# Summing five units of the first key block in five PSUM banks between the shift's modulation blocks, and running the later modulation blocks five steps later

## The edit

The matmuls of the first five units of key block 0 are taken out of the steps and put in four quarters. Each quarter adds four channel chunks to five sums, which stay in banks 2 to 6, and stands behind the next shift block's product (the last two quarters both behind the last block). Steps 0 to 4 then have no projection of their own. Key block 0 is loaded ahead of modulation blocks 4 to 7, and key block 1 ahead of block 8. The 16 row blocks run after steps 6, 9, ..., 51 in place of 1, 4, ..., 46.

```diff
--- before.py
+++ after.py
@@ -139,7 +139,14 @@
 
 MODS = [4, 5, 6, 7, 0, 1, 2, 3, 8, 9, 10, 11, 20, 21, 22, 23] + list(range(12, 20))
 
-MOD_STEP = {1 + 3 * _i: 8 + _i for _i in range(16)}
+MOD_STEP = {6 + 3 * _i: 8 + _i for _i in range(16)}
+
+EARLY = 5
+
+
+def proj_bank(p):
+
+    return 2 + p if p < EARLY else p % 2
 
 
 SCORES = {}
@@ -666,14 +673,15 @@
             g.dma_start(gwtb, dram["gwt"]).then_inc(const_pool, 16)
             g.dma_start(trib, dram["tri"]).then_inc(const_pool, 16)
             g.dma_start(rowsA[0:1, :], dram["bv"]).then_inc(const_pool, 16)
-            for i in range(2, 8):
+            for i in range(2, 4):
                 load_mod(g, i)
             g.wait_ge(ln_tr, 8)
             load_blk(g, 0)
-            load_mod(g, 8)
+            for i in range(4, 8):
+                load_mod(g, i)
             g.wait_ge(ln_tr, 16)
             load_blk(g, 1)
-            for i in (9, 10, 11):
+            for i in (8, 9, 10, 11):
                 load_mod(g, i)
             g.wait_ge(u_mm, 8)
             load_blk(g, 2)
@@ -886,9 +894,9 @@
             w, ld, nth = blk_at[c]
             if u == 0:
                 t.wait_ge(ld, 16 * nth)
-            if p == 0:
-                t.wait_ge(col_v, col_ops(7))
-            if p >= 2:
+            if p < EARLY + 2:
+                t.wait_ge(col_v, col_ops(8))
+            else:
                 t.wait_ge(u_ev, p - 1)
             is_v = c in (4, 5)
             for ic in range(NIC):
@@ -898,9 +906,6 @@
                 else:
                     lhs = w[:, ic * 512 + (u // 2) * 128:ic * 512 + (u // 2) * 128 + 128]
                     rhs = hT[:, ic * 1024 + (u % 2) * 512:ic * 1024 + (u % 2) * 512 + 512]
-                if p == 0 and ic % 4 == 0:
-                    t.wait_ge(aff_a, ic // 2 + 2)
-                    t.wait_ge(aff_v, ic // 2 + 2)
                 ins = t.matmul(P[p % 2], lhs, rhs, start=(ic == 0), stop=(not is_v and ic == NIC - 1))
                 if ic in (4, 9):
                     pe_pending(t, p, ic // 5)
@@ -909,6 +914,21 @@
                                start=False, stop=True)
             ins.then_inc(u_mm, 1)
             pe_pending(t, p, 2)
+
+        def pe_early(t, q):
+
+            w, ld, nth = blk_at[0]
+            t.wait_ge(ld, 16 * nth)
+            t.wait_ge(aff_a, 2 * q + 2)
+            t.wait_ge(aff_v, 2 * q + 2)
+            for u in range(EARLY):
+                for ic in range(4 * q, 4 * q + 4):
+                    ins = t.matmul(P[proj_bank(u)],
+                                   w[:, ic * 512 + (u // 2) * 128:ic * 512 + (u // 2) * 128 + 128],
+                                   hT[:, ic * 1024 + (u % 2) * 512:ic * 1024 + (u % 2) * 512 + 512],
+                                   start=(ic == 0), stop=(ic == NIC - 1))
+                if q == 3:
+                    ins.then_inc(u_mm, 1)
 
         def pe_norm2(t, n):
             u, b = n % 4, n // 4
@@ -1030,16 +1050,20 @@
             pe_mod_col(t, 0)
             for i in range(5, 8):
                 pe_ln(t, i)
-            for i in range(1, 8):
+            for i in range(1, 5):
                 pe_mod_col(t, i)
+            for q in range(4):
+                if q < 3:
+                    pe_mod_col(t, 5 + q)
+                pe_early(t, q)
             t.wait_ge(const_pool, 16 * 9)
             t.wait_ge(const_v, 12)
             for p in range(LAST):
                 if qk_unit(p - 6) is not None:
                     pe_inv(t, qk_unit(p - 6))
-                if p < STEPS:
+                if EARLY <= p < STEPS:
                     pe_proj(t, p)
-                elif p < STEPS + 32:
+                elif STEPS <= p < STEPS + 32:
                     pe_wo(t, p - STEPS)
                 if qk_unit(p - 1) is not None:
                     pe_norm2(t, qk_unit(p - 1))
@@ -1224,7 +1248,7 @@
             if n >= 2:
                 s.wait_ge(u_q, 2 * n - 2)
             col = bkc[:, n // 2:n // 2 + 1] if n < 16 else bqc[:, n // 2 - 8:n // 2 - 7]
-            s.activation(qb[n % 2], P[p % 2], AF.Identity, bias=col).then_inc(u_ev, 1)
+            s.activation(qb[n % 2], P[proj_bank(p)], AF.Identity, bias=col).then_inc(u_ev, 1)
             s.wait_ge(u_ev, p + 1)
             if n >= 2:
                 s.wait_ge(n2_mm, n - 1)
```

## The computation

```python
mod = (silu(c) @ wmod).reshape(4, 6, 1, 2048)
sa, ca, ga, sb, cb, gb = mod[:, 0], ..., mod[:, 5]
h = layernorm(x) * (1 + ca) + sa
x = x + ga * attention(h, Wq, bq, Wk, bk, Wv, bv, Wo, bo, R)    # ga, gb clamped away from 0
h = layernorm(x) * (1 + cb) + sb
x = x + gb * moe(h)                                             # 8 experts, top 2, and a shared one
# attention: q, k, v = h @ W.T + b; q, k are rotated, divided by their norm, multiplied by R;
# sin and cos of that are the features; kv = sum over heads of k feature x v; out = q feature x kv
```

## Baseline

| what | value |
|---|---|
| median of 3 runs | 1864.01 us (1857.72 to 1913.73) |
| the profiled execution, its own time | 1873.17 us |
| its span on the slowest core (core 7) | 1871.6 us |
| spans of the eight cores | 1830.9 to 1871.6 us |
| PE busy | 1383.1 us, 74% of the span |
| chain of waits that ends last | PE 40%, DMA 38%, DVE 7% |
| chain: DMA of modulation blocks (AW<-wmod) | 5% of the span |
| chain: projection matmuls (L904) | 9% |

### Profiler output for the unedited kernel

The page is one execution under the profiler, slowest core; times in us unless marked ns, Lnnn a source line. Parts: engine busy times, 40 slices in busy tenths (PEclk is TensorE's granted clock), DMA queues, the critical chain, the costliest instruction groups (busy, mean ns, idle before and its releaser), DMA issues.

```text
span 1871.6 us, 26554 instructions; the slowest of 8 cores (1830.9 to 1871.6 us)
## 1 busy us (share of the span) xinstructions
PE 1383.1 (74%) x7818; PEld 728.4 (39%) x7818; DVE 587.1 (31%) x1086; ACT 406.1 (22%) x680; POOL 289.2 (15%) x375
## 2 busy tenths in 40 slices
PE   3447898999768987499686987898889674635380
PEld 3212333333233433244345765666656431212130
DVE  4422576630455467400251101011010111221433
ACT  3212354531444233100233111121111200000000
POOL 1000000000001256120301110111101100121133
PEclk8767899999989999699887999999999887767695
DMA  9999999988977345897768688988889699999987
GB/s 220 175 170 170 168 184 170 163 145 164 90 96 174 96 146 188 182 191 122 191 237 188 103 135 135 167 135 137 142 136 171 170 183 212 213 239 194 286 250 243
DMA packets 82717, 321.98 MB, mean 172 GB/s; under 512 B 18544, under 2 KB 18800, under 8 KB 68096
## 3 DMA queue, kind: packets, MB, share of 16 engines
q0 software_dynamic: 41248, 223.51, 68.6%
q1 hardware_dynamic: 32128, 80.00, 14.7%
q10 hardware_dynamic: 9216, 16.78, 3.1%
HBM read 454.05 MB, written 60.85 MB: 275 GB/s over the span
## 4 chain that ended last, share of the span: by engine, by line
PE 40%; DMA 38%; DVE 7%; issue 7%; another core or an unknown queue 3%; POOL 2%; ACT 2%; SPq 1%; DVEq 0%; ACTq 0%; POOLq 0%
DMA ring<-wup 12%; PE pb L1114 11%; PE pb L904 9%; PE pb L990 6%; DMA AW<-wmod 5%; DMA yd<-RS 5%; PE pb L952 3%; DMA AW<-yd,posI 3%; PE pb L844 3%; DMA w2r<-wdn 2%; DMA RS<-xin 2%; PE pb L1149 2%; DMA x1e<-R 2%; DMA AW<-sw3i 2%
## 5 line engine op out<-in xcount | busy, mean ns | idle before, releaser
L1114 PE MATMUL pb<-ring,RS 128*128 x2048 | 287.8, 274 | 54.9 <-DMA ring<-wup 31.5
L1114 PEld LDWEIGHTS pb<-ring,RS 128*128 128x128 bf16 x2048 | 198.9, 97 | 134.0 <-issue 91.5
L1149 PE MATMUL pb<-w2r,R 128*128 x512 | 129.5, 417 | 125.0 <-DMA w2r<-wdn 82.3
L1114 PE MATMUL pb<-ring,AW 128*128 x896 | 131.6, 274 | 9.4 <-DVE rowsA L1710 7.6
L1149 PEld LDWEIGHTS pb<-w2r,R 128*128 128x128 bf16 x512 | 53.5, 105 | 200.3 <-issue 150.8
L904 PE MATMUL pb<-R,RS 128*128 128x512 bf16 x512 | 123.6, 398 | 6.7 <-DMA RS<-wkt 6.7
L739 POOL DMA_DIRECT2D ring<-wup x128 | 67.9, 538 | 365.1 <-PE pb L1114 361.8
L1723 DVE TENSOR_TENSOR RS<-pb,AW 128x512 f32<-128x512 f32 x92 | 60.1, 685 | 199.9 <-DMA AW<-dmod 107.0
L990 PE MATMUL pb<-RS,AW 128*128 128x512 bf16 x512 | 113.7, 385 | 9.8 <-DMA AW<-sw1i 8.9
L1114 PEld LDWEIGHTS pb<-ring,AW 128*128 128x128 bf16 x896 | 87.2, 97 | 35.3 <-issue 16.3
L767 POOL DMA_INDIRECT AW<-yd,posI x64 | 63.6, 994 | 227.0 <-DMA yd<-RS 99.9
(11 more groups left out here) (225 smaller groups left out, 1758.1 us busy)
## 6 DMA issues: line engine op xcount, KB each, us to landing
ring<-wup POOLq DMA_DIRECT2D x128, 512.0 KB, 22.9
AW<-wmod POOLq DMA_DIRECT2D x24, 2048.0 KB, 23.1
w2r<-wdn POOLq DMA_DIRECT2D x27, 1024.0 KB, 40.6
yd<-RS SPq DMA_DIRECT2D x92, 256.0 KB
RS<-xin SPq DMA_DIRECT2D x8, 1024.0 KB, 24.5
R<-x1d SPq DMA_DIRECT2D x8, 1024.0 KB, 6.0
x1e<-R SPq DMA_DIRECT2D x8, 1024.0 KB, 5.2
AW<-x1e ACTq DMA_DIRECT2D x32, 256.0 KB
```

Source lines behind the costliest of these rows:

```text
L1114: ins = t.matmul(P[up_bank(m, i)][:, (i % 2) * 256:(i % 2) * 256 + 256], hg[b][:, k * 128:(k + 1) * 128], ring[k][:, bass.ds(off[b], 256)] ...
L1149: ins = t.matmul(P[n % 8], hb[b][:, k * 128:(k + 1) * 128], w2r[(8 * p + k) % NDN][:, bass.ds(off[b], 512)], start=(k == 0), stop=(k == 7))
```

## Forecast, written ahead of the run

Loads were taken to bound the kernel up to the first key units, PE after that. Step 5 24 us earlier, less 7 us for two later row blocks, gave 1864 - 17 = 1847 us, range 1833 to 1864.

## On the chip

Change in run time: +0.74%.

| what | before | after |
|---|---|---|
| median of 22 runs each | 1864.57 us | 1877.88 us |
| ratio of the two | | 1.0074, 95% interval 1.0053 to 1.0096 |
| step 5 starts (core 7) | 195.32 us | 172.05 us |
| step 48 starts (core 7) | 460.14 us | 442.45 us |
| longest wait of PE for the inverse (core 7) | 4.9 us | 36.3 us |

The change made the kernel slower by 0.7%, about 13 us.

What follows compares the result with a forecast made beforehand.

Steps and rivals of the forecast that it cites:

- Step 5 at about 171 us: Start of step 5, summed from the last shift block landing at 153.4 us: about 171 instead of 195.32 us, 24 us earlier.
- 3 us of wait for the evictions: Before step 5, the five evictions bunch up; an estimated 3 us of wait.
- The net of 17 us: Whole kernel: step 5 starts 24 us earlier, row blocks 8 and 9 give 7 us back; net 17 us.
- the kind of new wait that the range had room for: Load queue with nearly no room, steps earlier than their blocks: loads may become late, several us of new waits allowed.
- the 7 us: Row blocks 8 and 9, moved from before step 5 to where PE is the limit: 3.61 us each, 7 us back.
- Later loads are released by PE's progress, and the rest should shift with it: Everything after the early steps: shifts with PE's lead, so 1864 - 17 = 1847 us.
- The rival, two loads that hold up the reordering of the values: Last query and first output block loads beside the values' DRAM reordering hold up scores: 25 us, 1872 us; no separate chance.

## Looking back

### Why the prediction was wrong

The forecast was 1847 us, 17 us below before; measured were 1877.88 us against 1864.57, 13 us above.

**The main cause is the order of SyncE's queue.** With the row blocks five steps later, the last two run at steps 48 and 51, and their row stores stand in SyncE's program behind step 47's wait for the value stores and the eight gathers of the values. The store of step 48 was issued at 494.32 us, 44 us after its row was written: some 19 us of the wait, and 25 us of issuing the gathers. VectorE stood still for 39.31 us, waiting for this store before the row of step 51, which uses the same buffer; the inverse stood behind that row, and PE waited 36.3 us for the inverse. With only the gathers moved behind the last row store, the wait fell to 4.9 us, and the kernel took 0.9998 of before in place of 1.0074. With only the row blocks moved, and neither the early sums nor the new order of loads, the wait was there (33.3 us) and the kernel took 1.0124 of before. The Trainium skill, in "DMA: Bandwidth & Descriptors", section "Anatomy of one DMA — SWDGE (gpsimd) path", says that DMA engines wait on no semaphore, and that any wait is done by the issuing sequencer before dispatch. The section is on transfers that GpSimd issues. On SyncE the trace agrees for the wait: after the last value store, issued by 443.58 us, the queue issued nothing until 469.24 us, and the 2 KB row store stood behind a wait that was not its own.

**Step 5 at about 171 us: the time was right, the reason in part luck.** The forecast added it up from the last shift block on, with key block 0 loaded ahead and the early sums in idle time. Step 5 started at 172.05 us on core 7, 23.3 us earlier. The last shift block began at 155.27 us (forecast 153.4), its quarter's scale and shift took 2.37 us, and from the last early matmul to step 5, where 3 us of wait for the evictions was assumed, 2.8 us passed. But with the row blocks later alone, step 5 started at 172.01 us on core 4 (with the whole change 173.84 us there, before 198.62 us), because PE no longer met row blocks 8 and 9 before their loads had landed. The early sums alone, with the rows at their old steps, started it at 196.30 us there and took 0.9993 of before: PE then waited 11.88 and 4.38 us for those two blocks. So the earlier start came with the later rows. On top of them, with the queue repaired and two loads held back, the sums and their order of loads brought row block 8 forward from 188.4 to 182.7 us.

**The net of 17 us: too large, and nearly met at step 48 by luck.** The forecast was 24 us less 7 us for two row blocks that now run later. Step 48 started 17.7 us earlier (442.45 against 460.14 us), but up to there both kernels have 14 row blocks to do after step 5, so the 7 us were not yet paid. What was missing from the 23.3 us is a wait of 5.67 us for the second query block, the kind of new wait that the range had room for. Once the two late row blocks were paid, at the end of step 53, the lead was 10.6 us (472.41 against 483.00 us).

**"Later loads are released by PE's progress, and the rest should shift with it": the step that failed.** It took every later event to hang on PE. The row stores hang on SyncE's program, whose place for the gathers is step 47 whatever PE does. Each row store was counted as work of PE alone (3.61 us), and the chain row, store, buffer, next row, inverse was not followed; it cost the wait of 36.3 us. Nor did the return of the values shift with PE: on core 7 the last gather was issued by 494.22 us with the change and by 494.56 us before, though the last value store had been issued 17.7 us earlier. Even with the gathers moved behind the last row store, the values landed only 3.7 us earlier than before (500.6 against 504.3 us), and the kernel was not measurably faster (0.9998).

**The rival, two loads that hold up the reordering of the values: real, but not enough by itself.** It was priced at 25 us and at 1872 us in all, near the time measured. That is luck: with the loads where the change puts them and only the gathers moved on SyncE's queue, the kernel took 0.9998 of before. With the last query block held back until the value stores, and the first output block until the gathers, on top of that, the last query unit was reached at 563.7 us in place of 573.0, some 9 us, and the kernel took 0.990 of before (0.984 to 0.996; 0.9905 when run again). That is the size of the gain that was forecast, but not the change's own: it took two things more, and the kernel before with the same two was not run, so how much of the gain it would have had too is open. Also open is how far these loads lengthened the wait of 36.3 us, by slowing the stores and the gathers that stood ahead of the row store; the loads held back with the queue's order left as it was would tell, and was not run.

What stays open besides: at the last query unit the changed kernel is 22.8 us behind (599.8 against 577.0 us), at the end 13 us (10 to 18 by the interval). The first products of the shared expert still start 22.9 us later (797.7 against 774.8 us on the mean of the same cores), so what is given back is given back behind them; how, no run shows.

### What to carry to other kernels

When a step of a schedule is moved, follow each of its side products, a store, a buffer, a semaphore count, on the queue that carries it: SyncE took its program in order, and one wait and eight gathers in it held, for 44 us, a 2 KB store that VectorE needed. Check for every moved step whether it stays on the same side of every wait on all queues; here two of 16 crossed one. A lead counts only up to the next event that does not hang on the engine that leads: 10.6 us at step 53 were 3.7 us at the return of the values through DRAM, even with the queue's order repaired. Find that event before the lead is counted to the end.

### What the runs showed of the hardware

Eight gathers of 256 KB in runs of 256 bytes kept SyncE's queue for 17.14 to 19.35 us on the eight cores with the output block's load held back, and for 24.67 to 28.72 us on four cores with it issued 1 to 4 us ahead of them. In the kernel before, where that load is issued 18 to 21 us ahead, it was 14.90 to 18.38 us. So the time to issue a transfer with many small pieces is not fixed; here it was longer with a load beside it. The Trainium skill, in "DMA: Bandwidth & Descriptors", section "Queues, rings and completion order", says that each DMA engine takes turns between the queues that have work, a packet at a time; that fits, though no run here shows the turns themselves.

TensorE's granted clock, of the full 2.4 GHz, was 1.00 while PE was busy from 460 to 472 us, and 0.55 on the mean of the wait from 472 to 508 us, in which PE was busy for 0.41 us; the lower of its two levels, 1.2 GHz, is 0.5. Behind the wait the first projection step took 5.67 us in place of 3.63, at a mean clock of 0.61 from 508 to 515 us, and the next step took 3.63 us again.
